# Way in and state-space scan in one block with listed orders, and the skip term D*x on GpSimd

### Which function is being tuned?

```python
q = apply_rope(qkv[:, :, 0]).reshape(N, T, D_MODEL)
h = rmsnorm(q, norm_pre_w)
zxbcdt = h @ W_zxbcdt.T
...
dt = jax.nn.softplus(zxbcdt[..., -H_SSM:] + dt_bias)
...
xBC = jax.nn.silu(conv_out)
...
y = ssd(x_ssm, dt, A, Bm, Cm) + D_param[None, None, :, None] * x_ssm
y = rmsnorm(y * jax.nn.silu(z), norm_gated_w)
out = y @ W_out.T
return out + residual
```

### Which lines change?

One function `phase_mamba` takes the place of two. There is one block, and each engine runs a list of steps written out one by one, in which steps of the convolution and of the scan alternate. The scan's units go by pairs of sequences (0 and 1 through all chunks, then 2 and 3), with one bank each for the segment sums and for y in the first half and two in the second, and one for the masked product. dt comes from products of its own into one bank, in place of four extra columns of z. The product of the identity with `dx` (D*x) is gone: in units of chunk 0 VectorE adds `dx` where it copied y before, in the others GpSimd adds it ahead of the gate. ScalarE evicts the turned gate in one copy in place of two scaled ones, with the gate's weight multiplied into `w_out` once. Silu of the convolution covers two or four blocks per instruction. The transfer of `rope` and `cols` comes behind all four of x.

```diff
-def phase_mamba_in(core, io, shared):
+def phase_mamba(core, io, shared):
+    units = [(c, 2 * pair + k) for pair in range(2) for c in range(TPS) for k in range(2)]
+    HALF = NU // 2
...
+        def seg_ps(n):
+            return core.banks[4 if n >= HALF and n % 2 else 0]
+
+        def y_ps(n):
+            return core.banks[5 if n >= HALF and n % 2 else 1]
...
+            def gating(n):
+                pool.wait_ge(y_ready, n + 1)
+                pool.wait_ge(dx_ready, n + 1)
+                pool.wait_ge(z_done, tile_of(n) + 1)
+                if n >= 2:
+                    pool.wait_ge(ssq2_ready, n - 1)
+                    pool.wait_ge(g_turned, n - 1)
+                if units[n][0]:
+                    link(nc.gpsimd.tensor_tensor(dx[:, n % WRING, :], y[:, n % 2, :], dx[:, n % WRING, :], ALU.add))
+                nc.gpsimd.tensor_tensor(g[:, n % 2, :], dx[:, n % WRING, :] if units[n][0] else y[:, n % 2, :],
+                                        sz[:, tile_of(n), :], ALU.mult).then_inc(g_ready, 1)
...
+            taps(2, 0)
+            split_low(1)
+            split_low(2)
+            finish_dt()
+            taps(2, 1)
+            masking(0)
+            masking(1)
+            taps(2, 2)
+            mixing(0)
+            split_low(3)
+            masking(2)
+            mixing(1)
+            weigh_decay()
+            joining(0)
+            taps(2, 3)
...
+            def copy_gT(n):
...
+                nc.scalar.copy(gT[:, n % 2].rearrange("p k l -> p (k l)"), out_ps[:, 0:INNER]).then_inc(gT_ready, 1)
...
-                nc.tensor.matmul(ps[:, 0:INNER], core.ident[:], dx[:, n % WRING, :], start=True, stop=False)
                 pe.wait_ge(mix_ready, n + 1)
                 for h in range(HEADS):
                     dst = ps[:, HDIM * h:HDIM * (h + 1)]
                     ins = nc.tensor.matmul(dst, mix[:, n % 2, h, :], xdt[:, n % WRING, HDIM * h:HDIM * (h + 1)],
-                                           start=False, stop=h == HEADS - 1)
+                                           start=True, stop=True)
...
-            phase_mamba_in(core, io, sh)
-            core.end_phase()
-            phase_ssd(core, io, sh)
+            phase_mamba(core, io, sh)
             core.end_phase()
```

More of the change, by code:

```diff
@@ L107, in col @@
     return core.cols[:, a:a + n]
-def phase_mamba_in(core, io, shared):
+def phase_mamba(core, io, shared):
     nc = core.nc
+    units = [(c, 2 * pair + k) for pair in range(2) for c in range(TPS) for k in range(2)]
+    NU = len(units)
+    HALF = NU // 2
+    WRING = 4
+    state_no = {}
+    for n_, (c_, s_) in enumerate(units):
+        if c_ < TPS - 1:
+            state_no[n_] = len(state_no)
+    carried_no = {n_: k_ for k_, n_ in enumerate(n_ for n_ in range(NU) if units[n_][0])}
+    silu_no = (2, 4, 5, 6)
+    ADT, WDEC, DECAYS = 2, 3, 4
     with ExitStack() as ctx:
@@ new lines, in _ @@
+            fill_constants()
+            rsqrt_var(0)
+            rsqrt_var(1)
+            rsqrt_var(2)
+            add_q(0, 0)
+            add_q(0, 1)
+            add_q(1, 0)
+            rms_q(0)
+            rsqrt_var(3)
+            add_q(1, 1)
+            add_q(2, 0)
+            add_q(2, 1)
+            rms_q(1)
+            rms_norm(1)
+            add_residuals(0)
+            add_q(3, 0)
+            add_q(3, 1)
+            rms_q(2)
+            add_residuals(1)
+            rms_norm(2)
@@ new lines, in _ @@
+            rms_q(3)
+            rms_norm(3)
+            add_residuals(2)
+            weigh_x(0)
+            add_residuals(3)
+            weigh_x(1)
+            skip_x(0)
+            skip_x(1)
+            gate_w_out(0)
+            gate_w_out(1)
+            gating(0)
+            weigh_x(2)
+            weigh_x(3)
+            decay_x(0)
+            decay_x(1)
+            decay_x(2)
+            skip_x(2)
+            skip_x(3)
+            gating(1)
+            rms_g(0)
+            weigh_x(4)
@@ new lines, in _ @@
+            weigh_x(5)
+            skip_x(4)
+            decay_x(3)
+            skip_x(5)
+            rms_g(1)
+            weigh_x(6)
+            decay_x(4)
+            decay_x(5)
+            gating(2)
+            decay_x(8)
+            weigh_x(7)
+            rms_g(2)
+            skip_x(6)
+            weigh_x(8)
+            gating(3)
+            gating(4)
+            skip_x(7)
+            skip_x(8)
+            rms_g(3)
+            rms_g(4)
+            gating(5)
+            gating(6)
@@ new lines, in _ @@
+            rms_g(5)
+            weigh_x(9)
+            decay_x(9)
+            decay_x(10)
+            skip_x(9)
+            skip_x(10)
+            rms_g(6)
+            gating(7)
+            gating(8)
+            weigh_x(10)
+            weigh_x(11)
+            rms_g(7)
+            skip_x(11)
+            rms_g(8)
+            decay_x(11)
+            gating(9)
+            skip_x(12)
+            weigh_x(12)
+            weigh_x(13)
+            rms_g(9)
+            gating(10)
+            gating(11)
@@ L245, in _ @@
+            decay_x(12)
+            rms_g(10)
+            decay_x(13)
+            rms_g(11)
+            skip_x(13)
+            weigh_x(14)
+            weigh_x(15)
+            gating(12)
+            gating(13)
+            rms_g(12)
+            rms_g(13)
+            skip_x(14)
+            skip_x(15)
+            gating(14)
+            gating(15)
+            rms_g(14)
+            rms_g(15)
+            rsqrt_out(0)
+            rsqrt_out(1)
         @block.vector
@@ new lines, in joining @@
+            def joining(n):
+                c, s = units[n]
+                ps = y_ps(n)
+                dve.wait_ge(y_made, n + 1)
+                if c:
+                    dve.wait_ge(carried, carried_no[n] + 1)
+                    dve.wait_ge(dt_act, DECAYS)
+                    link(nc.vector.tensor_tensor(heads(y_off[:, n % 2, :]), heads(ps[:, INNER:2 * INNER]),
+                                                 per_head(decays[:, 0, tile_of(n), :]), ALU.mult))
+                if n >= 2:
+                    dve.wait_ge(g_ready, n - 1)
+                if c == 0:
+                    dve.wait_ge(dx_ready, n + 1)
+                nc.vector.tensor_tensor(y[:, n % 2, :], y_off[:, n % 2, :] if c else dx[:, n % WRING, :],
+                                        ps[:, 0:INNER], ALU.add).then_inc(y_ready, 1)
@@ new lines, in closing, with tile_stats @@
+            def closing(n):
+                c, s = units[n]
+                i = tile_of(n)
+                dve.wait_ge(xq_ready, s + 1)
+                dve.wait_ge(out_made, n + 1)
+                dve.wait_ge(rms2_ready, n + 1)
+                nc.vector.scalar_tensor_tensor(x[:, i, :], out_ps[:, INNER:INNER + P], rms2[:, i:i + 1], q[:, i, :],
+                                               ALU.mult, ALU.add).then_inc(x_ready, 1)
+            def tile_stats(n):
+                dve.wait_ge(x_ready, n + 1)
+                nc.vector.bn_stats(shared.ln.stats[:, tile_of(n), :], x[:, tile_of(n), :]).then_inc(stats2_ready, 1)
@@ L305, in _ @@
             normalise(1)
+            turn_q(0, 0)
+            turn_q(0, 1)
+            normalise(2)
+            turn_q(1, 0)
             statistics(3)
[L307 to L312, removed]
             rms_norm_first()
+            turn_q(1, 1)
+            turn_q(2, 0)
             normalise(3)
[L315 to L321, removed]
+            split_low(0)
@@ new lines, in _ @@
+            turn_q(2, 1)
+            taps(0, 0)
+            taps(0, 1)
+            turn_q(3, 0)
+            turn_q(3, 1)
+            taps(0, 2)
+            taps(0, 3)
+            taps(1, 0)
+            taps(1, 1)
+            taps(1, 2)
+            taps(1, 3)
+            add_dt_bias()
+            taps(2, 0)
[7 more added lines that the diff above has]
+            mixing(0)
@@ new lines, in _ @@
+            split_low(3)
[4 more added lines that the diff above has]
+            taps(2, 3)
+            mixing(2)
+            joining(1)
+            masking(3)
+            taps(3, 0)
+            taps(3, 1)
+            closing(0)
+            mixing(3)
+            taps(3, 2)
+            masking(4)
+            new_state(0)
+            split_low(4)
+            closing(1)
+            joining(2)
+            tile_stats(0)
+            new_state(1)
@@ new lines, in _ @@
+            new_state(2)
+            tile_stats(1)
+            masking(5)
+            joining(3)
+            mixing(4)
+            new_state(3)
+            joining(4)
+            masking(6)
+            mixing(5)
+            mixing(6)
+            new_state(4)
+            closing(2)
+            taps(3, 3)
+            masking(7)
+            joining(5)
+            split_low(5)
+            closing(3)
+            joining(6)
+            masking(8)
+            tile_stats(2)
+            mixing(7)
@@ new lines, in _ @@
+            mixing(8)
+            new_state(5)
+            closing(4)
+            new_state(8)
```

(474 more changed lines are left out.)

723 lines of the change are left out of this document (270 added, 453 removed).

### What does the profiler show before the change?

One profiled execution on the slowest core, in us unless ns is written; L12 is line 12 of the kernel. 1 busy time (PEld: TensorE's weight loads), 2 busy tenths in 40 slices (PEclk: granted clock), 3 DMA queues, 4 the chain that ended last, 5 costly groups with the idle time before them and its releaser, 6 DMA issues.

```text
span 532.9 us, 10369 instructions
## 1 busy us (share of the span) xinstructions
PE 480.4 (90%) x3638; PEld 324.3 (61%) x3638; DVE 394.3 (74%) x1053; ACT 362.6 (68%) x750; POOL 369.5 (69%) x455
## 2 busy tenths in 40 slices
PE   1777767899969999999999999999999999999995
PEld 1544336899944666666556575657565766676663
DVE  4677663799755668787988889788979787557764
ACT  1376788877537577698569685869586848668652
POOL 3433406999863855868988987898789778447562
PEclk9898897999977999999999999999999999999999
DMA  8000000220002000000000000000000000000000
GB/s 262 7 0 2 0 0 2 65 91 25 2 1 66 1 0 3 2 0 2 1 1 2 1 1 1 2 1 2 1 1 21 2 2 2 20 1 2 21 1 21
DMA packets 7011, 8.49 MB, mean 16 GB/s; under 512 B 560, under 2 KB 5168, under 8 KB 6960
## 3 DMA queue, kind: packets, MB, share of 16 engines
q1 hardware_dynamic: 6960, 7.83, 4.8%
HBM read 6.78 MB, written 1.05 MB: 15 GB/s over the span
## 4 chain that ended last, share of the span: by engine, by line
PE 52%; DVE 8%; POOL 5%; ACT 3%; issue 2%; DVEq 0%; POOLq 0%; ACTq 0%
PE bank L1086 9%; PE bank L1090 9%; PE bank L1087 9%; PE bank L1105 5%; PE bank L1107 5%; PE bank L1106 5%; PE bank L1222 3%; PE bank L1205 2%; PE bank L1148 2%; DVE x L1456 2%; PE bank L1149 1%; POOL b_hc L1737 1%; PE bank L1133 1%; PE bank L1112 1%; DVE b_hid L1440 1%
## 5 line engine op out<-in xcount | busy, mean ns | idle before, releaser
L1675 POOL TENSOR_TENSOR b_hid_lo<-b_hid,b_hid_hi 128x512 f16<-128x512 f32 x144 | 167.9, 1178 | 56.6 <-ACT b_hid_hi L1282 54.4
L1440 DVE SCALAR_TENSOR_TENSOR b_hid<-bank,b_silu 128x512 f32<-128x512 f32 x144 | 97.8, 687 | 60.3 <-ACT b_silu L1275 36.5
L1275 ACT ACTIVATE b_silu<-bank 128x512 f32<-128x512 f32 x144 | 85.9, 597 | 58.4 <-PE bank L1090 58.1
L1086 PE MATMUL bank<-x_hi,wsplit 128*128 128x512 f16 x288 | 110.2, 382 | 2.7 <-PEq L486 2.0
L1087 PE MATMUL bank<-x_hi,wsplit 128*128 128x512 f16 x288 | 110.2, 382 | 0.0
L1090 PE MATMUL bank<-x_lo,wsplit 128*128 128x512 f16 x288 | 110.2, 382 | 0.0
L1105 PE MATMUL bank<-wsplit,b_hid_hi 128*128 128x128 f16 x576 | 100.2, 219 | 4.3 <-DVE x L1456 2.6
L1282 ACT CAST b_hid_hi<-b_hid 128x512 f16<-128x512 f32 x144 | 88.2, 612 | 22.5 <-DVE b_hid L1440 22.3
L1107 PE MATMUL bank<-wsplit,b_hid_lo 128*128 128x128 f16 x576 | 100.2, 219 | 0.0
L1106 PE MATMUL bank<-wsplit,b_hid_hi 128*128 128x128 f16 x576 | 100.2, 219 | 0.0
L1456 DVE SCALAR_TENSOR_TENSOR x<-bank,b_w_branch,x 128x128 f32<-128x128 f32 x256 | 71.4, 341 | 16.1 <-PE bank L1107 16.0
(11 more groups left out here) (233 smaller groups left out, 974.3 us busy)
## 6 DMA issues: line engine op xcount, KB each, us to landing
moe_raw<-in_moe SPq DMA_DIRECT2D x9, 384.0 KB, 3.0
x<-in_x SPq DMA_DIRECT2D x4, 256.0 KB, 6.2
out<-x SPq DMA_DIRECT2D x4, 256.0 KB, 2.3
rope<-in_rope SPq DMA_DIRECT2D x1, 512.0 KB, 5.5
wzx<-in_wzx SPq DMA_DIRECT2D x1, 386.0 KB, 7.1
b_w_rkvo<-in_w_rkvo SPq DMA_DIRECT2D x1, 256.0 KB, 2.6
b_w_fk<-in_w_fk SPq DMA_DIRECT2D x1, 256.0 KB, 2.8
b_w_fv<-in_w_fv SPq DMA_DIRECT2D x1, 256.0 KB, 3.3
```

The source lines that it names most:

```text
L1086: nc.tensor.matmul(dst, hi, x_hi[:, q % 2, :], start=True, stop=False)
L1275: nc.scalar.activation(silu[:, 2 * (u % 2) + blk, :], gate_ps[blk][:, :], ACT.Silu, scale=GU_UNSCALE).then_inc(silu_ready, 1)
L1440: nc.vector.scalar_tensor_tensor(hid[:, 2 * (u % 2) + blk, :], up_ps[blk][:, :], GU_UNSCALE * H_SCALE, silu[:, 2 * (u % 2) + blk, :], ALU. ...
L1675: nc.gpsimd.tensor_tensor(hid_lo[:, slot, :], hid[:, 2 * (u % 2) + blk, :], hid_hi[:, slot, :], ALU.subtract).then_inc(lo_ready, 1)
```

### How fast was the old version?

| | before |
|---|---|
| median of 3 runs | 534.57 us (534.24 to 534.76) |
| profiled execution, its own time | 534.59 us |
| span of that execution's trace | 532.9 us |
| busy in the span: TensorE, VectorE, ScalarE, GpSimd | 480.4, 394.3, 362.6, 369.5 us |
| busy in the first 160.8 us | 120.5, 110.7, 101.1, 93.4 us |

### Faster or slower?

New time over old: 0.9611, so faster.

| | before | after |
|---|---|---|
| median | 534.4 us (533.09 to 534.76, 4 runs) | 513.39 us (512.25 to 514.75, 4 runs) |
| ratio, 95% interval | | 0.9611 (0.9582 to 0.964) |
| profiled execution, its own time | 534.59 us | 514.75 us |
| span of its trace | 532.9 us | 513.0 us |
| body's first instruction on GpSimd | 160.74 us | 141.31 us |

The change is faster by 21 us. The two traces differ by 19.9 us in span, and 19.4 us of that lie ahead of the body's first instruction; the body takes as long as it did.

The account below looks back on a forecast made before the run. VectorE was the floor: 98.4 us at 80% behind 22 us gives 145 us, about 147 with the closing chain, some 14 us less than 160.7; predicted 520.5 us, range 509 to 531 us.

Parts of the forecast that it names:

- the scan's units now run in the gaps of the convolution: Way in, 22 to 83.4 us: the scan's first units fill its gaps; merged, the body begins some 14 us before 160.7.
- the 80%: From 22 us to the body: VectorE's assumed busy share, putting the end at 22 + 98.4/0.8 = 145 us.
- VectorE's 98.4 us of work: VectorE behind the 22 us mark: 41.0 + 52.5 + 4.9 us, hardly changed, a floor of 120 us without a gap.
- four engines near 95 us each: Way in and scan merged: four engines so loaded, in fixed orders, will not run gapless.
- its last term: End of the scan: the closing chain, taking the end from 145 to about 147 us.
- the additions: Scan on GpSimd: twelve additions at 0.82 us, 9.9 us more on its 84.0, so 94 us.
- the feared loss: Scan: GpSimd with the additions paces it, overlap lost, table loads on top, about 545 us; chance of slower 0.07.
- The table loads: ScalarE, way in and scan: about four more loads of 1.28 us, because Silu and Exp alternate.
- dt needs nine of sixteen convolution blocks: Way in: GpSimd's scan needs dt, which must wait for nine of the sixteen blocks; no time given.

### Why was the prediction right, and why the gain was larger?

**The main cause is overlap.** The change took the time from 534.4 to 513.39 us, because the scan's units now run in the gaps of the convolution, as the prediction said. With the same block, steps and banks, but the units' work moved behind the way in and the chain for dt left early, the kernel took 545.67 us (ratio 1.0177 to the kernel before beside it, 1.0149 to 1.0204, against 0.9611, 0.9582 to 0.964, for the change). So without the interleaving the rest of the change gains nothing. The interleaving of the units' work is worth about 5.7%, or 30 us, against these lists, which are the change's own, sorted, and 9 to 10 us slower than the kernel before; why they are slower wasn't tested, and lists written for a sequence might lose less. Against the kernel before itself, with the skip term on TensorE in both, the interleaved kernel gains about 17 us (ratio 0.9677).

TensorE's clock goes along with the overlap, and the prediction left it out. From 22 us to the body TensorE is busy for 100.2 us with the change, at a granted clock of 1.00 up to the closing chain, and for 114.4 us with the sorted lists, at 0.83 and 0.86, with about the same number of products (617 and 615). How much of the gain comes by the clock and how much by the filled gaps no run separates.

**The end came where VectorE's work over 80% put it, but the 80% was a lucky estimate.** The prediction took VectorE's 98.4 us of work from 22 us to the body, put its density (its busy share) at 80%, and came to 145 us. With the change VectorE is busy for 54.44 + 34.98 + 6.24 = 95.7 us of the 119.3 us from there to the body, which is 80.2%. It was 98.4 of 138.7 us, 71%, before, with 67% in the way in (41.0 of 61.4 us) and 78% in the scan (52.5 of 67.6 us), and no row gave 80%. Nor is it shown that VectorE sets the end. The prediction spoke of four engines near 95 us each and gave TensorE no sum; TensorE's rows before give 44.0 + 63.0 + 5.4 - 9.5 = 102.9 us, more than VectorE's, and it took 100.2 us. Of VectorE's 23.6 idle us with the change, 16.4 are waits that end with a product of TensorE. The largest of its waits, 22 to 141.3 us (what waited, for what, total us, times, longest):

```profile
DVE x L589 <- PE bank L1165: 4.1, 3, 1.9
DVE state L562 <- PE bank L1147: 3.3, 2, 2.6
DVE x L589 <- POOL rms L344: 2.9, 2, 2.5
```

**The gain was put too small by the sum's work and its last term.** It was forecast as 14 us and measured as 21. Two terms were mis-sized. VectorE's work from 22 us on, taken as unchanged, fell by 2.7 us: 0.6 us more is done before 22 us, and the nine low halves of the weight split take 1.9 us less, 989 ns each in place of 1,198. At 80% the 2.7 us are 3.4 us of time. And 2 us were added for a closing chain whose work was in the 98.4 us already. Without both errors the sum gives 22 + 95.7/0.8 = 141.6 us; the body began at 141.3 us, a fit that rests on the lucky 80%. The remaining 1.6 us of the 21 lie in the body (0.5 us) and in the spread of the runs, 512.25 to 514.75 us, of which the profiled one was the slowest.

**That the additions fit GpSimd beside the overlap was right, and the feared loss exists in its parts.** The prediction's way to a slower kernel was that GpSimd, with the additions on it, paces the scan and the overlap is lost, 545 us. Its terms don't give that time: 534.6 us with 9.9 us of additions and 5.1 us of table loads are 549.6 us. One run shows the pacing: the skip term alone moved to GpSimd in the old order made 543.05 us of 533.95, with GpSimd busy for 93% of the scan and VectorE waiting 15.5 us for it. Another shows the lost overlap: with the units' work behind the way in the merged kernel takes 545.67 us, but GpSimd is busy for only 68.3 of the scan's 88.9 us there, so that it paces this one isn't shown. Interleaved, the scan's work on GpSimd starts at 52.23 us in place of 83.45, and 10.2 us of additions find room.

**The skip term's move doesn't explain the gain.** With the product with the identity put back into the interleaved order the kernel takes 515.7 us, ratio 0.9677 (0.9636 to 0.9717). A small gain from the move, up to a few us, is neither shown nor ruled out. The same move on the kernel before cost 9 us.

**Nor does a shorter hand-over.** With the chain for dt and the first splits left until behind the way in as well, the merged kernel without interleaving takes 551.07 us, ratio 1.0325. Hiding them is worth 1.5%, 8 us, with the stages in sequence, and by itself it leaves the kernel slower than before.

**The table loads were counted rightly, and no run tests what they cost.** Nine loads in place of five, 1.28 us each, are 5.1 us more on ScalarE. From 22 us to the body it still has less to do (93.2 us against 97.0), since it lost the copies of dt and one eviction per unit and does 2.3 us more before 22 us.

**That dt needs nine of sixteen convolution blocks holds for the lists only.** The step of VectorE that starts dt waits for products of the normalised tokens, 1.4 us for them with the change, and for nothing of the convolution; only the order in VectorE's list puts its last step behind the ninth block's taps.

### What carries over to other kernels?

When one stage is bound by a chain of waits and the next by full engines, look for the first result of the early stage that the late one can use (here dt, which the lists finish behind the ninth of sixteen convolution blocks), and write each engine's list so that both stages' work alternates. For a forecast, add up the work of every engine across both stages, and count the closing chain once. The density by which that work is divided isn't given by the rows before: VectorE's was 71% in sequence, 80% interleaved, and 64% with the same lists sorted by stage. Whether moving work to another engine is free depends on the order around it: moving the skip term from TensorE to GpSimd cost 9 us in the old order, where it filled GpSimd to 93% of the scan, and in the interleaved one no time that the runs show.

### What did the runs show of the hardware?

GpSimd's products of 128x256 take 0.61 us or 1.06 us for the same instruction. In the kernel after:

```profile
68.81 0.61 POOL L307 TENSOR_TENSOR dx<-xtok,cols 128x256 f32<-128x256 f32 x1
...
69.96 1.06 POOL L307 TENSOR_TENSOR dx<-xtok,cols 128x256 f32<-128x256 f32 x1
```

VectorE, in the same microseconds:

```profile
67.27 2.32 DVE L505 SCALAR_TENSOR_TENSOR xbc<-bank,cols,xbc 128x511 f32<-128x511 f32 x3 [0.21 <-ACT xbc L778]
...
69.76 0.79 DVE L548 TENSOR_TENSOR mix<-expo,gm 128x512 f32<-128x512 f32 x1
70.47 2.31 DVE L505 SCALAR_TENSOR_TENSOR xbc<-bank,cols,xbc 128x511 f32<-128x511 f32 x3
```

The long one began 0.2 us into a VectorE product of two operands in SBUF and ended some 0.5 us behind it; the taps, with one operand in PSUM, ran from 67.27 to 69.59 us and didn't stretch the short one at 68.81 us. The Trainium skill, page "SBUF — State Buffer", section "SBUF: two separate sides", states that VectorE with two SBUF inputs and GpSimd hold a shared pair of ports by an exclusive lock; the 1.06 us beside the 0.61 us agrees with it.

A table load took 1,283 ns in every run, and the Exp behind it started at once (the load at 87.57 us, the activation at 88.87 us, in the run with every step of the scan behind the way in). The Trainium skill, page "ScalarE: Activation LUTs", section "What ACT_TABLE_LOAD costs", adds a drain of about 1,380 ns to the same 1,283 ns; in that run the instruction before the load ended at 87.55 us, and no such gap stands before or behind it.

TensorE's granted clock was 0.87 from 22 to 83.4 us before and 1.00 with the change, where TensorE is busy for 56.2 in place of 44.0 of these 61.4 us; the convolution's products, 704 ns in the mean before, took 598 ns. In the closing chain, where it is busy for 3.2 of 9.3 us, the clock is 0.50, its level of 1.2 GHz, in the kernel after.

The time of GpSimd's power function grows with its few columns: 0.55 us in the mean for one column per partition and 1.02 us for four in the kernel before, 1.67 and 1.99 us for the two of eight columns in the kernel after.
